# Sorting the tokens of a first expert layer by expert, in a twelve-layer transformer kernel

**Trace summary.** The page is one execution under the profiler, slowest core; times in us unless marked ns, Lnnn a source line. Parts: engine busy times, 40 slices in busy tenths (PEclk is TensorE's granted clock), DMA queues, the critical chain, the costliest instruction groups (busy, mean ns, idle before and its releaser), DMA issues. The chain is left out here.

```text
span 2713.5 us, 50015 instructions
## 1 busy us (share of the span) xinstructions
PE 2368.8 (87%) x17161; PEld 1838.7 (68%) x17161; DVE 1573.3 (58%) x4299; ACT 1291.7 (48%) x3702; POOL 710.5 (26%) x1354
## 2 busy tenths in 40 slices
PE   5998899998999699799899799979985899994397
PEld 4666577777999577688777566658863577773264
DVE  3777566663222456577566577758866566664523
ACT  2776456553444356322477477722221456551132
POOL 2110345330000033233211166610000233331164
PEclk8999899998999999899999899979986899996598
DMA  5000000000000100000000000000020000000012
GB/s 171 1 1 1 1 1 1 1 1 30 1 1 1 53 1 1 1 1 1 28 2 2 1 1 2 2 1 1 1 94 0 1 3 5 5 3 4 8 41 77
DMA packets 19083, 37.85 MB, mean 14 GB/s; under 512 B 3105, under 2 KB 13809, under 8 KB 17713
## 3 DMA queue, kind: packets, MB, share of 16 engines
q1 hardware_dynamic: 16276, 29.40, 3.2%
q0 software_dynamic: 2560, 5.25, 0.6%
HBM read 29.92 MB, written 4.75 MB: 13 GB/s over the span
## 5 line engine op out<-in xcount | busy, mean ns | idle before, releaser
L712 POOL TENSOR_SCALAR prob<-prob,share 128x256 f32<-128x256 f32 x640 | 294.4, 479 | 486.3 <-DVE share L2075 486.3
L924 ACT ACTIVATE prob<-psS,peak 128x256 f32<-128x256 f32 x640 | 294.8, 472 | 247.6 <-DVE peak L2051 247.6
L640 POOL TENSOR_TENSOR rstd<-ve,mhalf 128x2 f32<-128x2 f32 x104 | 72.4, 696 | 950.6 <-DVE ve L1713 950.6
L1136 PEld LDWEIGHTS psT<-ident,prob 128*128 128x128 f32 x2048 | 229.7, 144 | 91.0 <-issue 79.0
L1136 PE MATMUL psT<-ident,prob 128*128 128x128 f32 x2048 | 287.6, 285 | 0.7 <-ACT probT L829 0.6
L2051 DVE TENSOR_REDUCE peak<-psS 128x2 f32<-128x512 f32 x320 | 206.2, 686 | 129.9 <-PE psS L1275 129.9
L1443 PE MATMUL psO<-wA,hT 128*128 128x128 f32 x1600 | 222.8, 281 | 19.9 <-DVE hT L2192 8.8
L1443 PEld LDWEIGHTS psO<-wA,hT 128*128 128x128 f32 x1600 | 213.8, 193 | 38.7 <-issue 14.2
L2210 DVE SCALAR_TENSOR_TENSOR x<-psO,wexp,x 128x128 f32<-128x128 f32 x384 | 116.6, 345 | 193.2 <-PE psO L1140 191.9
L1275 PE MATMUL psS<-qz 64*128 64x256 f32 x1280 | 182.0, 403 | 9.0 <-ACT prob L924 9.0
L1303 PE MATMUL psO<-probT,kv 128*64 128x256 f32 x1280 | 173.4, 392 | 5.7 <-DVE probT L2082 5.7
(11 more groups left out here) (422 smaller groups left out, 5332.5 us busy)
## 6 DMA issues: line engine op xcount, KB each, us to landing
wA<-in_L0f_up SPq DMA_DIRECT2D x1, 2048.0 KB, 17.2
wA<-in_L0f_down SPq DMA_DIRECT2D x1, 2048.0 KB, 21.4
wA<-in_L3f_gate SPq DMA_DIRECT2D x1, 2048.0 KB, 7.5
wA<-in_L3f_up SPq DMA_DIRECT2D x1, 2048.0 KB, 12.0
wA<-in_L3f_down SPq DMA_DIRECT2D x1, 2048.0 KB, 16.4
wB<-ys SPq DMA_DIRECT2D x16, 128.0 KB, 2.4
wB<-in_L1f_w SPq DMA_DIRECT2D x3, 512.0 KB, 4.5
wA<-in_L2f_gate SPq DMA_DIRECT2D x1, 1152.0 KB, 5.1
```

The lines of the kernel that those rows point to most:

```text
L712: ins = g_.tensor_scalar(z, z, share[:, 2 * (g % 2) + i, t:t + 1], 1.0, ALU.mult, ALU.mult)
L924: ins = a_.activation(prob[:, 2 * (g % 2) + i, 256 * t:256 * t + 256], psS[i][:, 256 * t:256 * t + 256], ACT.Exp, bias=peak[:, i, t:t + 1] ...
L1136: return nc.tensor.transpose(out_, in_, ident[:, :])
```

**Timings so far.**

| what | us |
|---|---|
| median of 3 runs (2708.97 to 2715.65) | 2711.51 |
| the profiled execution | 2715.63 |
| its span | 2713.5 |
| TensorE busy (share of the span) | 2368.8 (87%) |
| VectorE busy | 1573.3 (58%) |
| ScalarE busy | 1291.7 (48%) |
| GpSimd busy | 710.5 (26%) |
| L0f: logits of the experts in SBUF | at 639.6 |
| L0f: last batch summed up, last statistics begin | at 890.2 |
| L3f: search of the largest begins | at 2533.1 |
| L3f: last rows of results sent | at 2697.6 |

**Reference program.**

```python
# the third layer
gates = xf @ gate_w.T + gate_b
weights, indices = jax.lax.top_k(gates, TOP_K)          # TOP_K = 2
weights = jax.nn.softmax(weights, axis=-1)
out = jnp.zeros_like(xf)
for e in range(NUM_EXPERTS):                            # 8
    w_e = jnp.sum(weights * (indices == e), axis=-1, keepdims=True)
    h = jax.nn.gelu(xf @ w1[e] + b1[e], approximate=False)
    out = out + w_e * (h @ w2[e] + b2[e])
...
# the last layer
pi = _sinkhorn(-logits)
_, top_idx = jax.lax.top_k(pi, TOP_K)                   # TOP_K = 2
g = jnp.einsum('nd,efd->enf', xf, W_gate)
u = jnp.einsum('nd,efd->enf', xf, W_up)
y = jnp.einsum('enf,edf->end', jax.nn.silu(g) * u, W_down)
for k in range(TOP_K):
    out = out + y[top_idx[:, k], n_ar] * pi[:, k:k + 1]
```

**Change tried.** L0f is sorted as L3f is. It has the same 40 tiles, no gate product, a bias of the hidden layer added by VectorE from a copy spread over all partitions (`first_row`, loaded by its own DMA), Gelu applied by ScalarE while it copies the turned tile out of PSUM, and the second bias added by one more product into the same PSUM bank. `x` is summed and normalized after all tiles are back. In both sorted layers the two largest are found by two searches of the maximum in place of a comparison of all pairs, and the one-hot matrices are compared from bf16 numbers in place of f32.

```diff
+SORTED = ["L0f", "L3f"]
...
+            keep_rows("L0f")
+            sp.wait_ge(s_bias_split, 5 * BIAS_CHUNKS)
+            sp.dma_start(first_row, d["L0f_b1"].broadcast_to([P, 4096])).then_inc(s_load["b1"], 16)
             for l in LAYERS:
                 if l not in FREED_BY:
                     continue
                 prev = FREED_BY[l]
+                if prev == "L0f":
+                    bring_back("L0f")
...
-                elif layer != "L3f":
-                    if layer == "L3a":
+                else:
+                    if layer in SORTED:
+                        all_done(pool, layer)
                         ready_plan()
-                    for b in range(B):
-                        inverse_root()
-                else:
-                    carry_rows()
+                        carry_rows(layer)
+                    if layer != "L3f":
+                        for b in range(B):
+                            inverse_root()
...
-                        copy(midT[:, (z - 1) % 2, :], psO[(z - 1) % 2][:, :]).then_inc(s_tile_midT, 1)
+                        a_.activation(midT[:, (z - 1) % 2, :], psO[(z - 1) % 2][:, :],
+                                      ACT.Copy if layer == "L3f" else ACT.Gelu).then_inc(s_tile_midT, 1)
...
-                    mm(set_of(z)[0][:, :], gotT[:, z % 2, :], expert_cols("gate", z, 0, 512), start=True, stop=True)
+                    if layer == "L3f":
+                        mm(set_of(z)[0][:, :], gotT[:, z % 2, :], expert_cols("gate", z, 0, 512), start=True, stop=True)
                     mm(set_of(z)[1][:, :], gotT[:, z % 2, :], expert_cols("up", z, 0, 512), start=True, stop=True).then_inc(s_tile_up, 1)
...
+                    if layer == "L0f":
+                        ins = mm(o, onesb[:, :], bias_parts[:, bass.ds(part_of[z] * P + ROWS["L0f_b2"], P)], start=False, stop=True)
...
                 hot = tile_hot[:, :, 0:40]
-                link(tt(hot, iota[:, 0:40].unsqueeze(1).broadcast_to([P, 32, 40]),
-                        tile_f.unsqueeze(2).broadcast_to([P, 32, 40]), ALU.is_equal))
+                link(tt(hot, iota_b[:, 0:40].unsqueeze(1).broadcast_to([P, 32, 40]),
+                        tile_b.unsqueeze(2).broadcast_to([P, 32, 40]), ALU.is_equal))
                 ts(tile_hot[:, :, 40:80], hot, row_id, None, ALU.mult)
-                tt(hot, hot, iota[:, 1:33].unsqueeze(2).broadcast_to([P, 32, 40]), ALU.mult)
+                tt(hot, hot, iota_b[:, 1:33].unsqueeze(2).broadcast_to([P, 32, 40]), ALU.mult)
                 for i in range(2):
                     js = slice(16 * i, 16 * i + 16)
-                    tt(place_hot[:, js, :], iota.unsqueeze(1).broadcast_to([P, 16, P]),
-                       place_f[:, js].unsqueeze(2).broadcast_to([P, 16, P]), ALU.is_equal).then_inc(s_rt_dve, 1)
+                    tt(place_hot[:, js, :], iota_b.unsqueeze(1).broadcast_to([P, 16, P]),
+                       place_b[:, js].unsqueeze(2).broadcast_to([P, 16, P]), ALU.is_equal).then_inc(s_rt_dve, 1)
...
+                            part = (word[z // 8] >> (3 * (z % 8))) & 7
+                            other = first_row[:, bass.ds(part * 512, 512)]
...
-                        tt(mid[:, z % 2, :], gate_s[:, z % 2, :], set_of(z)[1][:, :], ALU.mult).then_inc(s_tile_mid, 1)
+                        tt(mid[:, z % 2, :], set_of(z)[1][:, :], other, ALU.mult if layer == "L3f" else ALU.add).then_inc(s_tile_mid, 1)
...
+            def add_back(layer, b):
+
+                nth = SORTED.index(layer)
+                dve.wait_ge(s_back[b], 32 * (nth + 1))
+                for k in range(2):
+                    for t in range(T):
+                        n = T * b + t
+                        share_k = sk_e[:, n, k:k + 1] if layer == "L3f" else give[:, k, n:n + 1]
+                        ins = stt(x[:, n, :], y_back(layer, k)[:, n, :], share_k, x[:, n, :], ALU.mult, ALU.add)
+                    if k == 0:
+                        link(ins)
+                ins.then_inc(s_final, 1)
+                dve.wait_ge(s_final, B * nth + b + 1)
+
+            def top_two(src, E, ra, rb):
+
+                c0, c1, c2 = r_s[:, 0:16], r_s[:, 16:32], r_s[:, 32:48]
+                hits = r_s[:, 48:176].rearrange("p (n e) -> p n e", e=8)
+                rest = r_a[:, 128:256].rearrange("p (n e) -> p n e", e=8)
+                for one, top, of in ((ra, c0, src), (rb, c1, rest)):
+                    if of is rest:
+                        link(stt(rest, ra, -3e38, src, ALU.mult, ALU.add))
+                    link(v.tensor_reduce(top, of, AX.X, ALU.max))
+                    link(tt(hits, of, over_e(top, E), ALU.is_equal))
+                    link(tt(hits, hits, earliest.unsqueeze(1).broadcast_to([P, NT, E]), ALU.mult))
+                    link(v.tensor_reduce(c2, hits, AX.X, ALU.max))
+                    link(tt(one, hits, over_e(c2, E), ALU.is_equal))
...
+                    for b in range(B + 1):
+                        if b < B:
+                            add_back(layer, b)
+                        if layer != last_block:
+                            if b:
+                                tail_center(layer, b - 1)
+                            if b < B:
+                                tail_moments(layer, b)
```

More of the change, by code:

```diff
@@ L79 @@
 _at = 0
-for _n, _w in [("L0f_b1", 32), ("L1a_b", 4), ("L1f_b1", 8), ("L2x_bq", 1), ("L2x_bk", 1)]:
+for _n, _w in [("L1a_b", 4), ("L1f_b1", 8), ("L2x_bq", 1), ("L2x_bk", 1)]:
     COLS[_n] = _at
@@ L228, in build @@
             n_quad += 4 * B
-        if l in FFN:
+        if l in FFN and l not in SORTED:
             per = sum(c if FFN[l]["glu"] else c // 2 for c in FFN[l]["chunks"])
@@ L245, in build @@
     for l in LAYERS:
-        if l in FFN and FFN[l]["glu"]:
+        if l in FFN and FFN[l]["glu"] and l not in SORTED:
             glu_first[l] = hop0[l] - n_glu
@@ L348, in build @@
         iota, steps128, row_id, eights, spare = cut(320, 128), cut(448, 16), cut(464, 1), cut(466, 40), cut(1904, 40)
+        earliest = cut(1976, 8)
+        iota_b = cut(1984, 64).bitcast(BF16)
+        give = cut(1944, 32).rearrange("p (k n) -> p k n", k=2)
         picked, counted = cut(640, 64).bitcast(BF16), cut(704, 64).bitcast(BF16)
@@ L365, in build, with y_back, y_bank, z0 @@
         midT = hT[:, :, :, :].rearrange("p a c n -> p (a c n)")[:, 0:1024].rearrange("p (i n) -> p i n", i=2)
-        y_back = W["wB"][:, :].rearrange("p (k n d) -> p k n d", k=2, d=D)
+        first_row = W["wA"][:, 8192:12288]
+        def y_back(layer, k):
+            return (oT if k else xT(layer)).rearrange("p (n d) -> p n d", d=D)
+        def y_bank(layer, z):
+            return psM[z % 2][:, 128:256] if layer == "L3f" else set_of(z)[0][:, 0:128]
+        def z0(layer):
+            return SLOTS * SORTED.index(layer)
         set_of = lambda z: ((psS[0], psS[1]), (psT[0], psT[1]))[z % 2]
@@ L416, in h_state @@
             return qz[:, 1536 + 256 * (b % 2):1792 + 256 * (b % 2)]
-        s_load = {n: sem(f"s_load_{n}") for n in ["x", "ctx", "vec", "bias", "rel", "gw"] + LAYERS}
+        s_load = {n: sem(f"s_load_{n}") for n in ["x", "ctx", "vec", "b1", "bias", "rel", "gw"] + LAYERS}
         s_relbias = sem("s_relbias")
@@ L565, in _, with keep_rows, bring_back @@
                         sp.dma_start(bias_raw[part:part + 1, :], d["rows"]).then_inc(s_load["bias"], 16)
+            def keep_rows(layer):
+                kept_view = d["kept_" + layer].rearrange("(n p) d -> p n d", p=P)
+                for b in range(B):
+                    sp.wait_ge(s_xn, B * LAYERS.index(layer) + b + 1)
+                    sp.dma_start(kept_view[:, T * b:T * b + T, :], xn[:, :, :]).then_inc(s_xn_kept, 16)
+            def bring_back(layer):
+                for i in range(4):
+                    sp.wait_ge(s_sent[i], 16 * ((z0(layer) + SLOTS) // 4))
+                y_view = d["ys_" + layer][0:CHOSEN, :].rearrange("(k n p) d -> p k n d", k=2, p=P)
+                for b in range(B):
+                    for k in range(2):
+                        sp.dma_start(y_back(layer, k)[:, T * b:T * b + T, :], y_view[:, k, T * b:T * b + T, :]).then_inc(s_back[b], 16)
+            keep_rows("L0f")
+            sp.wait_ge(s_bias_split, 5 * BIAS_CHUNKS)
+            sp.dma_start(first_row, d["L0f_b1"].broadcast_to([P, 4096])).then_inc(s_load["b1"], 16)
             for l in LAYERS:
@@ L575, in _ @@
             o_view = out.rearrange("(n p) d -> p n d", p=P)
-            kept_view = d["kept"].rearrange("(n p) d -> p n d", p=P)
+            keep_rows("L3f")
+            bring_back("L3f")
             for b in range(B):
[L578 to L582, removed]
-            for b in range(B):
[L584 to L587, removed]
+                sp.wait_ge(s_final, B * SORTED.index("L3f") + b + 1)
                 sp.dma_start(o_view[:, T * b:T * b + T, :], x[:, T * b:T * b + T, :]).then_inc(s_out, 16)
@@ L743, in ready_plan, with carry_rows @@
                 then(g.tensor_copy(spare, whole[:, 0:40]))
```

(148 more changed lines are left out.)

76 lines of the change are left out of this document (34 added, 42 removed).

**Estimate beforehand.** The prediction took TensorE to bound the dense third layer; some 93 us saved there, some 3 in the search and 2 in the comparisons of the last layer gave 2711.5 less 98, about 2613 us, 8 times in 10 between 2598 and 2634.

**Effect.** Change in run time: -3.4%.

The kernel after takes 2619.44 us (median of 4 runs, 2617.18 to 2625.23) where the kernel before takes 2710.72 us (median of 4, with one run more than ahead of the prediction); the ratio is 0.9664, 95% interval 0.9643 to 0.9684. That is 91 us less, between 86 and 97. The two profiled executions differ by more, 2713.5 and 2615.4 us of span, 98.1 us; the first lies at the slow end of its series and the second at the fast end, and what that means is told further down.

What follows compares the result with a forecast made beforehand.

Steps and rivals of the forecast that it cites:

- its 40 tiles: Third layer, first expert layer: 40 sorted tiles in place of the dense experts, 105 us with filling.
- the pace of a tile: Third layer's tiles: TensorE at 2.5 us a tile, GpSimd close behind with two indirect transfers, 2.5 us too.
- The price for TensorE: Third layer's tiles: 138 us less 43.5 for the gate product, plus 0.2 a tile for the bias: 2.5 us a tile.
- Search and slots of the two largest: Third layer, ahead of the tiles: 20 us with the new search, less about 2 if 16-bit comparisons help.
- the bias and the prefix matrices: Third layer, ahead of the tiles: 1.5 us added to the search and slots.
- The way back through memory: Third layer, between the end of the tiles and the first sum: 5.5 us.
- Summing and normalizing: Third layer, behind the tiles, VectorE alone: eight batches, 1.2 us sums and some 1.7 statistics and centring each, 23 us, last 1.8.
- the last centring: End of the third layer: at about 799 us where it stood at 892, some 93 us saved.
- the end of the tiles: Third layer: the tiles end at 769 us, with fetching begun 4 us after the search and slots.
- the gain of 16-bit numbers: Comparisons in both sorted layers: about 2 us less in the third layer if they help, 2 in the last.
- The cold start: Recurrent layer, behind the third layer: a cold start of TensorE may cost 1 or 2 us.

**Why the prediction was right, and where it was off.**

The kernel became 91 us faster (2710.7 to 2619.4 us, ratio 0.9664, interval 0.9643 to 0.9684) because the third layer no longer sends all 2048 tokens through all eight experts. The layer took 261.6 us before and 168.5 after in the traces, 93.1 us less. With the two small parts of the change alone, in the last layer, the kernel took 3.5 us less than the kernel before run beside it, between 0.8 and 6.2. The forecast was 2613 us, between 2598 and 2634.

**What was saved.** The forecast took the dense layer as bound by TensorE (237.5 of 238.0 us busy) and priced its 40 tiles from the tiles of the last layer, less the gate product, at 105 us with filling. From the first rows turned on TensorE (663.3 us) to the last result copied (770.0) it was 106.8 us. This held.

**What sets the pace of a tile.** The forecast put TensorE and GpSimd side by side at 2.5 us a tile. Over all tiles it was 2.50 us, and away from both ends 2.57. For GpSimd that was right: a fetch of 0.97 us and a store of 0.99, with 0.30 us before each, are 2.56 us. For TensorE it was too much: with the indirect stores taken from GpSimd, and plain ones issued by SyncE in their place, a tile took 2.36 us in the same stretch and TensorE was busy all the time, and with one product less on TensorE it stayed at 2.57. So GpSimd sets the pace. The price for TensorE came from dividing all 138 us of the last layer's tiles by 40, with the filling, the emptying and 4.7 us of idle TensorE in them. The same trace of the kernel before, away from both ends (stretch, its us, busy us and instructions of TensorE, its weight loads, VectorE, ScalarE and GpSimd, then granted clock, DMA share and GB/s):

```profile
2580.00:2680.00 100.00, 99.87 (x525) 64.58 (x523) 27.14 (x62) 37.71 (x91) 59.65 (x61) 1.00 0.14 41
```

With 17 products a tile that is 3.24 us each; less 1.09 for the gate product and with the 0.22 that the bias product took it gives 2.37 us, which is what TensorE needed. The error did not show in the time, as GpSimd needed 2.57. The Trainium skill (GPSIMD Engine Reference, Key points) says of GpSimd to use it for indirect DMAs, as the "only option". All indirect transfers of this kernel are indeed issued by it; no run here tried another engine for one.

**What became serial.** Search and slots of the two largest were forecast at 18 us in the third layer, and 1.5 us for the bias and the prefix matrices. Measured: 20.1 us (639.44 to 659.52) and 1.4. The way back through memory was forecast at 5.5 us and took 5.4. Summing and normalizing was forecast at 2.9 us a batch with a last 1.8; it took 2.68 us from batch to batch (778.94 to 795.03 us is six of them) and 21.9 from the first sum to the last centring, in place of 24.8. So the last centring, forecast at about 799, came at 797.4, in an execution that was 1.5 us ahead when the layer began. The 28 us from the last result copied to the end of the last centring, 22.5 of them VectorE alone, and some 21 ahead of the tiles are what the sorting pays; TensorE gave up 137.6 us of work over the whole kernel, and the span shrank by 98.1.

**Where the misses cancelled.** Counted from the last centring of the layer ahead, the third layer's own last centring was forecast after 168.6 us and came after 168.5. Its terms were not that close: the search and slots took 2.1 us more than forecast and the tiles 1.8 more, the summing and normalizing took 2.9 less, and the forecast wrote 769 for the end of the tiles where its own terms add up to 768.1. That these cancel is luck.

**The step that failed.** Beside the price of a tile on TensorE this is the gain of 16-bit numbers. The forecast counted on about 2 us in each sorted layer if the 16-bit comparisons help, 4 of its 98 us. They bring nothing: two comparisons of 2048 columns take 4.48 us from bf16 and 4.49 from f32. The Trainium skill (VectorE: DVE Perf Modes, What auto-detection actually checks) has the rule: the double rate asks that every tensor is 16-bit "with step ±1". Here one input repeats a single number along the innermost dimension, a step of 0, and the trace agrees, with 1.09 ns a column in either format. One product in the kernel after multiplies two bf16 tensors of 128 columns without such a repeat; it took 0.22 us, where the addition of 128 columns of f32 a microsecond ahead of it took 0.29:

```profile
638.07 0.29 DVE L1980 TENSOR_TENSOR lg<-lg,wide 128x128 f32<-128x128 f32 x1 [8.57 <-ACT lg L860]
...
639.18 0.22 DVE L1967 TENSOR_TENSOR qz<-qz 128x128 bf16<-128x128 bf16 x1
```

No run here took the repeat away from the comparison itself. The search did bring what was forecast: search and slots of the last layer fell from 23.0 to 20.0 us, all of it the search.

**The cold start.** A slow clock of TensorE behind the idle 29 us of summing up was forecast to cost 1 or 2 us in the recurrent layer, a term that the sum of 98 us left out. The granted clock was 0.55 in those 29 us, and the first four products of the recurrent layer took 2.05 us where the same four of the next batch took 1.13. They had taken 2.04 us before too, behind a wait of only 3.3 us. From the last centring ahead of it to its own last centring the recurrent layer took 57.61 us in the kernel before, 57.65 with the small parts alone, and 57.96 in the profiled execution of the kernel after. In the three other traces with the sorted layer it took 58.71, 58.87 and 59.09 us. The granted clock over this stretch is 0.90 in the kernel before, 0.88 in the kernel after and 0.85 in those three; the rows, with the same columns, are of the kernel before, of the kernel after, and of the one with one bias product less for each tile:

```profile
892.03:949.64 57.61, 36.78 (x152) 27.44 (x152) 27.59 (x94) 23.20 (x57) 5.62 (x9) 0.90 0.15 62
```

```profile
797.39:855.35 57.96, 37.21 (x152) 27.59 (x152) 27.57 (x94) 23.16 (x57) 5.61 (x9) 0.88 0.15 61
```

```profile
791.98:851.07 59.09, 38.31 (x152) 28.41 (x152) 27.58 (x94) 23.20 (x57) 5.62 (x9) 0.85 0.15 60
```

So the cost was 0.35 us in one execution and 1.1 to 1.5 in three, and the forecast's term held in these.

**What stays open.** The medians say 91 us, the traces of one execution each 98. Without the 16-bit term the forecast would have been 94 us less, and with a cold start of 1 or 2 us in the sum 92 or 93. Some us of the difference are the spread between executions: the traces show an execution at the slow end before and the fastest of four after, the last centring ahead of the third layer, up to which the kernels do almost the same, came between 623.5 and 630.4 us in six traces, and the kernel before ran from 2707.9 to 2715.4 us in the 13 runs beside the experiments. Four runs of the kernel after don't settle the last 1 or 2 us. With the comparisons back at f32 the median was 2623.6 us, 4 us above that of the kernel after, with overlapping intervals and equal durations of the comparisons; I can't assign that to a cause.

**What to carry to other kernels.**

Where each token needs two of eight experts, sorting into tiles pays as soon as the removed products outweigh what becomes serial; price the routing ahead and the summing behind from rows, since both stand alone (21 and 28 us here, where 238 us of dense experts became 109 us of tiles). Take the price of a tile from the middle of such a stretch, not from the whole divided by its tiles, which holds the filling and the emptying (3.24 and 3.45 us in the last layer). Price the engine that issues the indirect transfers beside the one that computes: at two a tile it was the bound as soon as TensorE needed less than 2.57 us, and then trimming the products gained nothing. The busy share alone would not have told: TensorE was busy 83.1 of 85 us where GpSimd set the pace, and did 9% more products once the stores were gone. Before rewriting operands to 16 bits, look at the innermost step of every operand.

**What was not expected of the hardware.**

On VectorE 1280 columns of bf16 took 0.55 us in the multiplication by one number for each partition and 1.49 us in the multiplication by a broadcast tensor; the comparison of two broadcast tensors of 1280 columns took 1.49 us too, whether they were read as bf16 or f32. The first bias spread over 128 partitions, 2048 KB from a row of 16 KB, landed in 7.3 us and ahead of its first use. The granted clock of TensorE did not rise at the same point of the same work: the second tile's product with the first matrix took 1.30 us in the profiled execution of the kernel after and 1.92 in three kernels that do the same up to there but for the format of the compared numbers in one of them.
